# A vision-transformer tower on one core: the weights of the first projection are split on two other engines, and the opening loads are put in a new order

### Which function is being tuned?

```python
h = patches(x) @ W.T + b                       # W: 256 x 768
n = layernorm(h)
Q, K, V = n @ wq + bq, n @ wk + bk, n @ wv + bv  # 256 x 256 each
a = softmax(Q @ K.T / 4) @ V                   # per image and group of 16 columns
r = layernorm(a @ wo + bo + n) * gamma + beta
h = h + r
g = layernorm(h)
# 8 experts take their 9 best tokens of each image: gelu(g @ w1) @ w2, weighted, added to h
```

### What does the change do?

The six splits of the projection weights leave VectorE: ScalarE makes the high parts after unit 0's patches, GpSimd the low parts. The bias scaling and the ones for the attention's values move to the end of VectorE's unit 0. The low parts of the token weights stand ahead of unit 0's regrouping. The loads are issued in another order: projection weights and row biases ahead of unit 1's pixels, then the bias columns, then `wo` and the gate. The one counter that all of them fed becomes three.

```diff
-        s_wts = sem("weights_in")
-        WTS = 14
+        s_wts, s_bias, s_late = sem("weights_in"), sem("biases_in"), sem("late_weights_in")
...
+            def projection_part(n, k):
+                src, dst = ((wq_s, wq_p), (wk_s, wk_p), (wv_s, wv_p))[n]
+                if n == 2:
+                    return src[:, k], [t[:, k] for t in dst]
+                return src[:, k].rearrange("p (j d) -> p d j", d=HD), [t[:, k].rearrange("p (d j) -> p d j", d=HD) for t in dst]
...
                 load_x(0, 0)
+                for dst, v in ((wq_s, wq), (wk_s, wk), (wv_s, wv)):
+                    sp.dma_start(dst[:], v.rearrange("(k p) n -> p k n", p=P)).then_inc(s_wts, 16)
+                for k, v in enumerate((bv, bo, gamma, beta, tok_b)):
+                    sp.dma_start(rowb[:, k, :], v.partition_broadcast(TT)).then_inc(s_bias, 16)
                 load_x(1, 1)
...
-                        sp.dma_start(colb[:, k, h:h + 1], src).then_inc(s_wts, 16)
-                for k, v in enumerate((bv, bo, gamma, beta, tok_b)):
-                    sp.dma_start(rowb[:, k, :], v.partition_broadcast(TT)).then_inc(s_wts, 16)
-                for dst, v in ((wq_s, wq), (wk_s, wk), (wv_s, wv), (wo_s, wo), (gate_s, gate_w)):
-                    sp.dma_start(dst[:], v.rearrange("(k p) n -> p k n", p=P)).then_inc(s_wts, 16)
+                        sp.dma_start(colb[:, k, h:h + 1], src).then_inc(s_bias, 16)
+                for dst, v in ((wo_s, wo), (gate_s, gate_w)):
+                    sp.dma_start(dst[:], v.rearrange("(k p) n -> p k n", p=P)).then_inc(s_late, 16)
...
-                pool.wait_ge(s_wts, WTS * 16)
+                count = 0
+                for n in range(3):
+                    for k in range(KD):
+                        src, part = projection_part(n, k)
+                        count += 1
+                        pool.wait_ge(s_wph, count)
+                        nc.gpsimd.tensor_tensor(part[1], src, part[0], ALU.subtract).then_inc(s_wp, 1)
+                pool.wait_ge(s_bias, 9 * 16)
...
-                        pe.wait_ge(s_wp, 6 * KD)
+                        pe.wait_ge(s_wp, 3 * KD)
...
+                    if isinstance(j, int) and j == 0:
+                        act.wait_ge(s_bq4, 1)
...
                 patches(0)
-                act.wait_ge(s_wts, WTS * 16)
-                act.wait_ge(s_bq4, 1)
+                act.wait_ge(s_wts, 3 * 16)
+                for n in range(3):
+                    for k in range(KD):
+                        src, part = projection_part(n, k)
+                        nc.scalar.activation(part[0], src, ACT.Copy).then_inc(s_wph, 1)
...
-                regroup(0, 0, 1)
                 for k in range(3):
                     dve.wait_ge(s_wTc, k + 1)
                     nc.vector.tensor_tensor(wT[1][:, 2 * k:2 * k + 2, :], bank[k][:].rearrange("p (k n) -> p k n", k=2),
                                             wT[0][:, 2 * k:2 * k + 2, :], ALU.subtract).then_inc(s_wTl, 1)
+                regroup(0, 0, 1)
                 low_patches(0)
                 regroup(1, 1, 1)
-                dve.wait_ge(s_wts, WTS * 16)
-                nc.vector.tensor_scalar(colb[:, 0, :], colb[:, 0, :], HD ** -0.5, None, ALU.mult).then_inc(s_bq4, 1)
-                count = 0
-                for k in range(KD):
...
-                    for dst, src in views:
-                        nc.vector.tensor_copy(dst[0], src).then_inc(s_wp, 1)
-                        count += 1
-                        dve.wait_ge(s_wp, count)
-                        nc.vector.tensor_tensor(dst[1], src, dst[0], ALU.subtract).then_inc(s_wp, 1)
-                        count += 1
-                dve.wait_ge(s_z, 2)
-                for k in range(2):
-                    ones = mk[0:TT, M_A3:M_A3 + 3].unsqueeze(1).to_broadcast([TT, 3 * HEADS, 3])
-                    nc.vector.tensor_copy(vb[k][:, :, :, :, HD].rearrange("p c g s -> p (c g) s"), ones).then_inc(s_one, 1)
+                dve.wait_ge(s_bias, 9 * 16)
+
+                def scale_and_ones():
+                    nc.vector.tensor_scalar(colb[:, 0, :], colb[:, 0, :], HD ** -0.5, None, ALU.mult).then_inc(s_bq4, 1)
+                    dve.wait_ge(s_z, 2)
+                    for k in range(2):
+                        ones = mk[0:TT, M_A3:M_A3 + 3].unsqueeze(1).to_broadcast([TT, 3 * HEADS, 3])
+                        nc.vector.tensor_copy(vb[k][:, :, :, :, HD].rearrange("p c g s -> p (c g) s"), ones).then_inc(s_one, 1)
...
                     last.then_inc(s_x1, 1)
+                    if isinstance(i, int) and i == 0:
+                        scale_and_ones()
                 over_units(dve, body)
...
                 if q == 1:
+                    pe.wait_ge(s_late, 2 * 16)
                     pe.wait_ge(s_sub, AU * AQ - 1)
```

More of the change, by code:

```diff
@@ L166, in build @@
         s_wTl, s_pTl, s_x1Tl = sem("wT_low"), sem("patches_low"), sem("x1T_low")
-        s_bq4, s_wp = sem("bq_scaled"), sem("weights_permuted")
+        s_bq4, s_wph, s_wp = sem("bq_scaled"), sem("weights_permuted"), sem("weights_low")
         cN = [sb(top, f"cN{k}", [TT, 2, D]) for k in range(2)]
@@ L495, in vector @@
                                             wT[0][:, 2 * k:2 * k + 2, :], ALU.subtract).then_inc(s_wTl, 1)
+                regroup(0, 0, 1)
                 low_patches(0)
                 regroup(1, 1, 1)
-                dve.wait_ge(s_wts, WTS * 16)
-                nc.vector.tensor_scalar(colb[:, 0, :], colb[:, 0, :], HD ** -0.5, None, ALU.mult).then_inc(s_bq4, 1)
-                count = 0
-                for k in range(KD):
-                    views = [([t[:, k].rearrange("p (d j) -> p d j", d=HD) for t in dst],
-                              src[:, k].rearrange("p (j d) -> p d j", d=HD)) for dst, src in ((wq_p, wq_s), (wk_p, wk_s))]
-                    views.append(([t[:, k] for t in wv_p], wv_s[:, k]))
-                    for dst, src in views:
-                        nc.vector.tensor_copy(dst[0], src).then_inc(s_wp, 1)
-                        count += 1
-                        dve.wait_ge(s_wp, count)
-                        nc.vector.tensor_tensor(dst[1], src, dst[0], ALU.subtract).then_inc(s_wp, 1)
-                        count += 1
-                dve.wait_ge(s_z, 2)
-                for k in range(2):
-                    ones = mk[0:TT, M_A3:M_A3 + 3].unsqueeze(1).to_broadcast([TT, 3 * HEADS, 3])
-                    nc.vector.tensor_copy(vb[k][:, :, :, :, HD].rearrange("p c g s -> p (c g) s"), ones).then_inc(s_one, 1)
+                dve.wait_ge(s_bias, 9 * 16)
[5 more added lines that the diff above has]
+                        nc.vector.tensor_copy(vb[k][:, :, :, :, HD].rearrange("p c g s -> p (c g) s"), ones).then_inc(s_one, 1)
                 def copy_values(j, par, used):
```

### What did one profiled run look like?

One profiled execution on the slowest core, in us unless ns is written; L12 is line 12 of the kernel. 1 busy time (PEld: TensorE's weight loads), 2 busy tenths in 40 slices (PEclk: granted clock), 3 DMA queues, 4 the chain that ended last, 5 costly groups with the idle time before them and its releaser, 6 DMA issues.

```text
span 571.9 us, 12207 instructions
## 1 busy us (share of the span) xinstructions
PE 514.0 (90%) x4366; PEld 461.5 (81%) x4366; DVE 396.7 (69%) x943; ACT 252.3 (44%) x544; POOL 242.7 (42%) x209
## 2 busy tenths in 40 slices
PE   2679999997789979869978999999999999999896
PEld 2579899897546645648867899999999999999775
DVE  1678888787558857549985685959577685956343
ACT  1324453452448756325535763634435263633232
POOL 3024323325689965012234645464544445461000
PEclk9779999999889989969968999999999999999999
DMA  5606866748958676963001252222223222200054
GB/s 174 180 20 107 128 114 128 131 80 108 140 111 105 96 117 69 98 146 129 17 1 57 78 185 75 76 73 73 73 75 116 102 73 73 73 0 1 23 146 117
DMA packets 138854, 52.73 MB, mean 92 GB/s; under 512 B 111544, under 2 KB 133308, under 8 KB 138812
## 3 DMA queue, kind: packets, MB, share of 16 engines
q1 hardware_dynamic: 138812, 52.17, 43.2%
HBM read 38.01 MB, written 14.14 MB: 91 GB/s over the span
## 4 chain that ended last, share of the span: by engine, by line
PE 54%; SPq 15%; DVE 14%; DMA 9%; issue 4%; ACT 3%; DVEq 0%; ACTq 0%
PE bank L1350 18%; PE bank L1337 16%; DMA xraw<-in_x 5%; SPq L206 5%; PE bank L1489 3%; PE bank L1236 3%; PE bank L410 3%; SPq L262 2%; SPq L199 2%; SPq L299 2%; DVE pT_lo L483 2%; DMA cN<-c_scratch 2%; PE bank L398 2%; PE bank L1476 1%; DVE hb L985 1%
## 5 line engine op out<-in xcount | busy, mean ns | idle before, releaser
L1350 PE MATMUL bank<-hidden_lo,w_hi 128*128 128x324 f32 (+1 forms) x256 | 76.8, 300 | 0.0
L1337 PE MATMUL bank<-xin_hi,w_hi 128*128 128x324 f32 (+1 forms) x256 | 76.0, 297 | 0.3 <-ACT hidden L1375 0.2
L1350 PE MATMUL bank<-hidden_hi,w_lo 128*128 128x324 f32 (+1 forms) x256 | 76.2, 298 | 0.0
L1350 PE MATMUL bank<-hidden_hi,w_hi 128*128 128x324 f32 (+1 forms) x256 | 76.1, 297 | 0.0
L1337 PE MATMUL bank<-xin_hi,w_lo 128*128 128x324 f32 (+1 forms) x256 | 75.7, 296 | 0.0
L1337 PE MATMUL bank<-xin_lo,w_hi 128*128 128x324 f32 (+1 forms) x256 | 75.5, 295 | 0.0
L228 POOL TENSOR_TENSOR Kbd<-mk,Kc 128x1152 f32<-128x1152 f32 x32 | 67.8, 2150 | 18.1 <-ACT Kc L680 16.1
L1424 DVE TENSOR_TENSOR hidden_lo<-hidden,hidden_hi 128x252 fp32r<-128x252 f32 (+1 forms) x128 | 73.7, 576 | 0.0
L1390 POOL TENSOR_TENSOR w_lo<-w2s,w_hi 128x256 fp32r<-128x256 f32 x64 | 55.2, 877 | 43.0 <-ACT w_hi L1371 42.9
L1375 ACT ACTIVATE hidden<-bank 128x252 f32<-128x252 f32 (+1 forms) x128 | 52.7, 412 | 43.0 <-DVE hidden_lo L1424 23.3
L1384 POOL TENSOR_TENSOR w_lo<-w1s,w_hi 128x512 fp32r<-128x512 f32 x28 | 45.0, 1635 | 48.4 <-ACT w_hi L1362 48.4
(11 more groups left out here) (153 smaller groups left out, 1292.1 us busy)
## 6 DMA issues: line engine op xcount, KB each, us to landing
w1s<-in_L_ffn_w SPq DMA_DIRECT2D x8, 1024.0 KB, 4.9
w2s<-in_L_ffn_w SPq DMA_DIRECT2D x8, 1024.0 KB, 5.5
xraw<-in_x SPq DMA_DIRECT2D x30, 216.0 KB
v_scratch<-vs SPq DMA_DIRECT2D x11, 216.0 KB
q_scratch<-qs SPq DMA_DIRECT2D x22, 108.0 KB, 4.6
k_scratch<-ks SPq DMA_DIRECT2D x22, 108.0 KB, 6.1
cN<-c_scratch SPq DMA_DIRECT2D x11, 216.0 KB
qst<-q_scratch SPq DMA_DIRECT2D x8, 288.0 KB, 4.9
```

The costliest lines, as they stand in the source:

```text
L1337: last = nc.tensor.matmul(bank[i % 4][:, 0:HS[n]], w1p[a][:, k, m * P:(m + 1) * P], xp[b][:, k, OFF[n]:OFF[n] + HS[n]], start=(k == 0 and ...
L1350: last = nc.tensor.matmul(bank[4 + 2 * n + f][:, 0:HS[n]], w2p[a][:, m, f * P:(f + 1) * P], hp[b][:, m, OFF[n]:OFF[n] + HS[n]], start=(m = ...
```

### How long did it take before?

| what | value |
|---|---|
| time, median of 3 runs | 567.83 us (564.0 to 569.88) |
| the profiled execution's own time | 573.66 us |
| its span in the trace | 571.9 us |
| PE busy in the span | 514.0 us (90%) |
| DVE, ACT, POOL busy | 396.7, 252.3, 242.7 us |
| DMA, mean over the span | 92 GB/s |
| a POOL subtraction of 128x256 (`w_lo<-w2s,w_hi`, in the experts) | 877 ns, mean of 64 |
| an ACT copy of 128x256 (`w_hi<-w2s`, in the experts) | 411 ns, mean of 64 |

### What did the forecast say?

VectorE was taken to set the pace where the change acts. About 3.5 us from an earlier start of unit 1's product and half a microsecond from the clock sum to 4.0 us, giving 563.8 us, range 560.3 to 567.5.

### Faster or slower?

The kernel now needs 0.63% less time.

The kernel takes 565.15 us (561.82 to 570.1, 20 runs) against 569.0 us of before (564.0 to 572.96, 20 runs). The ratio is 0.9937, with a 95% interval of 0.9915 to 0.9959. By this ratio the change saves 3.6 us (569.0 times 0.0063), and the interval allows 2.3 to 4.8 (569.0 times 0.0041 and 0.0085); the two medians themselves differ by 3.85.

What follows compares the result with a forecast made beforehand.

Steps and rivals of the forecast that it cites:

- The low patches follow the high ones by one pair of copies, a gain of 2.9 us: Unit 1's low patches, freed from VectorE's weight splitting, start about 0.85 us behind the high ones, near 26.0 instead of 28.85.
- The token weights' low parts ahead of the regrouping bring about 0.6 us, since the pixels land at 10.43: VectorE's opening: low parts need not wait for unit 0's pixels, and the 0.96 us regrouping comes last; about 0.6 us gained.
- Unit 1's product would start near 28.1 us: TensorE's product of unit 1: the 2.9 and 0.6 us together start it about 3.5 us earlier.
- A shorter pause may keep the clock up; half a microsecond was counted: TensorE's clock in unit 1's product: at most some 2.4 us saved, VectorE's chain allows about 1 us, half a microsecond counted.
- The later units move forward as they are: Units after unit 1 keep the opening's gain unchanged: sum 4.0 us, giving 563.8 us.
- The strongest way to the other side: loads that land near 30 us: Row biases and bias columns, or unit 1's pixels, land near 30 us instead of by 22.87; kernel takes 570 us.

### Why was the prediction right in its size and wrong in one step?

The forecast was 563.8 us from 567.83, a gain of 4.0 us; measured were 3.6 us (2.3 to 4.8), 565.15 after 569.0. That the two lie so near is in part luck: one term came out with the other sign, and the terms as the traces show them add up to 2.99 us, not to 4.0. The main cause of the gain is that the six splits of the projection weights left VectorE, which had done them just ahead of the low parts of unit 1's patches, for which TensorE waited. With the splits back on VectorE and every other part of the change kept, the ratio to before was 1.0004 (0.997 to 1.0038), and unit 1's product started at 31.59 us, as it had before the change (31.64). With the change it starts at 29.20.

- *The low patches follow the high ones by one pair of copies, a gain of 2.9 us.* This held. From the turning of unit 1's patches to their product TensorE took 7.18 us before (24.46 to 31.64) and 4.34 after (24.86 to 29.20): 2.84 us.
- *The token weights' low parts ahead of the regrouping bring about 0.6 us, since the pixels land at 10.43.* This step failed. It took the pixels' landing as fixed, though the load order was changed in the same diff: they landed at 13.13, and the first patches were turned 0.86 us later than before, not earlier. Unit 1's patches were still 0.40 us late (24.86 against 24.46), so this term was -0.4 us instead of +0.6. Before the change, from 6.00 to 8.00 us, pixels were nearly all that was in flight; they moved 154 GB/s at a DMA share of 0.38, which is 6 of 16 engines. After the change the same stretch shows a share of 0.90, and weights and biases are in flight beside the pixels. With the load order of before and everything else of the change kept, the pixels were there by 11.10 us, and the patches were turned at 12.15, 1.18 us earlier than in the kernel before. Of this, 0.45 us came from the very first loads, which landed earlier in that execution (TensorE's first matmul at 5.81 instead of 6.26); the rest, about 0.7 us, is what the step promised, and it is there only with that load order.
- The new place of the low parts was worth having all the same. With the regrouping put first again, and the new load order kept, the ratio was 0.9982 (0.9955 to 1.0009) instead of 0.9937. Behind the landing of the pixels the patches then started after 2.90 us (12.46 to 15.36), as in the kernel before (10.43 to 13.33), and with the change after 1.06 (13.13 to 14.19). So the new place makes good 1.84 us of the 2.70 that the later pixels cost.
- *Unit 1's product would start near 28.1 us.* It started at 29.20, 2.44 us earlier than before instead of 3.5: the 2.84 us less the 0.40.
- *A shorter pause may keep the clock up; half a microsecond was counted.* The size came out; that the shorter pause brought it is not shown. The product took 6.55 us in the kernel before and 6.00 after, but its mean granted clock was 0.72: it still began at the lower of the two levels (1.2 and 2.4 GHz), and left it sooner than before (0.64 over that product). In all six traces the product began at that level, behind pauses of 3.06 to 5.90 us. The two shortest pauses (3.06 us with the change, 3.07 with the regrouping put first) had the shortest products, 6.00 and 6.01 us. But with only the splits moved, in the kernel before, the pause was shorter than before too (3.90 us against 5.90), and the product took longer, 7.13 us at 0.59.
- *The later units move forward as they are.* At the additions of units 1 and 2 the shift is 2.99 us each, the 2.44 of the start and the 0.55 of the product. It stays within the interval of the measured 3.6.
- *The strongest way to the other side: loads that land near 30 us.* It did not come. Unit 1's pixels landed at 22.31 us, later than before, but unit 0's product was still running until about 25. VectorE's first addition of a row bias, at 25.12, waited for that product and not for a load. ScalarE had the weights by 17.43.

How the parts go together: with only the splits moved, in the kernel before, ScalarE had to wait until 22.70 us for the last small load, so its copies pushed back the high parts of unit 1's patches; the ratio was 0.9987. With separate counters and the low parts first, but the load order of before, it was 0.9941, equal to the change's within the intervals. So the move of the splits is needed, and the new load order is not: what it wins at the weights (ready by 17.43 instead of 22.29 us) it pays at the pixels.

What stays open: from unit 3 on the shift between the two profiled executions grows from 2.99 to 4.75 us at unit 10. VectorE waited for pixels in these units five times in the one (3.8 us) and three times in the other (1.5 us). Four kernels with parts of the change, on a chip where the kernel before took 574.66 us, had five to seven such waits of 6.9 to 8.5 us. From the addition of unit 2 to that of unit 10 they took 85.7 to 87.8 us, against 84.4 before and 82.7 after the change. Two of them have the change's load order and counters (the one with the splits back on VectorE, and the one with the regrouping first), so these do not by themselves make the stretch shorter. Whether the change does anything there is not shown. The separate counters were not run apart from the new place of the low parts.

### What carries over to other kernels?

When an engine does one-time work between two steps of a pipeline's first round, look for what waits behind that work, and give it to an engine that is idle there; the copies must then have their data before that engine is wanted again. A new load order is a trade: ask for every load that moves ahead which transfer already in flight it may slow, and read the landing times again instead of keeping those of before. Where one trace differs by twice the measured gain, compare the stretch that the change touches, and let the repeated times decide on the rest.

### What did the runs show of the hardware?

Loads issued behind the pixels slowed the pixels that were already in flight. These are windows of the kernel before, then of the kernel after, with the DMA share (how busy the core's 16 DMA engines are on average) and the GB/s in the last two columns:

```profile
6.00:8.00 2.00, 1.74 (x8) 1.74 (x9) 0.00 (x0) 0.00 (x0) 0.00 (x0) 1.00 0.38 154
```

```profile
6.00:8.00 2.00, 2.00 (x10) 2.00 (x11) 0.00 (x0) 0.00 (x0) 0.00 (x0) 1.00 0.90 259
```

More bytes move in the second (259 GB/s against 154), and yet the pixels land 2.7 us later. In the traces' records of transfers a packet of unit 0's pixels (6144 bytes, 108 of them) took 0.24 us on average before the change and 0.34 after. With the load order put back, and the rest of the change kept, the pixels were there by 11.10 us and a packet took 0.26. The Trainium skill, "DMA: Bandwidth & Descriptors", section "Why a DMA increments its semaphore by 16 and not by 1", says that a copy runs on the largest number of engines, up to 16, that divides the slowest dimension of both its sides, always the lowest-numbered ones on this kind of queue. A pixel load has 6 images outermost and lands on 36 rows, the weights have 128 partitions on both sides: by that rule 6 engines and 16. The trace agrees with the 6: a share of 0.38 is 6 of 16. That the weights' packets ran on the pixels' engines fits the longer packets, but which engines a load used is not shown by any run here.

GpSimd and VectorE hold each other up. GpSimd's addition `x1b` took 1.93 us in the kernel before, beside VectorE's regrouping of the next pixels, and 1.29 after the change. Alone, VectorE regroups unit 1's pixels in 0.96 us (in the kernel with the splits back on VectorE); in the kernel after, while GpSimd subtracts, the same copy takes 1.39. The pair of small copies of ones into `vb` took 0.43 us with GpSimd idle (in the kernel with only the splits moved), and 1.53 us after the change, where they meet GpSimd's addition:

```profile
32.94 1.53 DVE L526 COPY vb<-mk 108x144 f32<-108x144 f32 x2
...
33.03 1.29 POOL L363 TENSOR_TENSOR x1b<-x1s,rowb 108x512 f32<-108x512 f32 x1 [0.55 <-DVE x1s L561]
```

They end at 34.47, just behind GpSimd's end at 34.32. "SBUF — State Buffer" of the Trainium skill, section "Who interferes with whom", says that a VectorE copy within SBUF can use a pair of ports that GpSimd uses too, and that the instruction issued first then holds the pair to its end while the other waits. The trace agrees: the copies end 0.15 us after GpSimd does, 1.1 us late. Here it cost next to nothing, since TensorE was at unit 1's product until 35.2 us.
